# A graph attention layer: the score products as 64-row products, two heads side by side, and an order by pairs of heads

### Which function is being tuned?

```python
h = jnp.maximum(_layernorm(x), 0.0)                    # x: 32 batches of 256 x 512
# graph layer on pe = h, 8 heads of 64, incidence matrix 256 x 256 per batch
def _attn(q, k, v, mask):                              # called twice per batch
    scores = jnp.einsum('bhid,bhjd->bhij', qh, kh) * SCALE
    scores = jnp.where(mask[:, None] > 0, scores, -jnp.inf)
    w = jax.nn.softmax(scores, axis=-1)
    return jnp.einsum('bhij,bhjd->bhid', w, vh)
edge = _ln(_attn(eq, nk, nv, mask_t) + pe)             # eq, nk, nv = linear(pe)
node = _ln(pe + _attn(nq, ek, ev, mask))               # nq = linear(pe), ek, ev = linear(edge)
out  = _ln(node + ffn2(gelu(ffn1(node))))              # 512 -> 2048 -> 512
x = x + out
```

### What was edited?

Q and K are kept as the projection gives them: a pair of heads fills 128 rows, head 0 the lower 64 and head 1 the upper 64. `q_cross` and `k_both`, the DMA that crosses Q and the zeros in `q_hi` go away; a hi or lo part of Q or K is written by two operations on 128 rows for each group in place of four on 64. The scores of a head are three 64-row products in place of two 128-row products, issued alternately for the two heads of a pair into two PSUM banks. All engines go by pairs: in turn p TensorE makes the scores of both heads, weighs the values of pair p-1 and transposes the probabilities of pair p itself, with side pieces at three places. `probs`, `probs_t_hi` and `probs_t_lo` hold two heads.

```diff
 SIDE_PIECES = [
-    ([(0, 0), (0, 1), (1, 0), (1, 1)], []),
-    ([(2, 0)], [(2, 1)]),
-    ([(3, 0)], [(3, 1)]),
-    ([(4, 0)], [(4, 1)]),
-    ([(5, 0)], [(5, 1)]),
-    ([(6, 0)], [(6, 1)]),
-    ([(7, 0)], []),
-    ([(7, 1)], []),
+    ([(0, 0), (0, 1), (1, 0), (1, 1)], [(2, 0)], [(2, 1)]),
+    ([(3, 0)], [(3, 1)], [(4, 0)]),
+    ([(4, 1)], [(5, 0)], [(5, 1)]),
+    ([(6, 0), (6, 1)], [(7, 0)], [(7, 1)]),
 ]
-SIDE_SPLITS = [[0, 1], [], [2], [3], [4], [5], [6], [7]]
+SIDE_SPLITS = [([0, 1], [], [], []), ([], [2], [3], []), ([], [4], [], []), ([], [5, 6], [], [7])]
...
-                at_least(pe_eng, s_exp, g - 1)
+                at_least(pe_eng, s_exp, h.head0 + 2 * p)
                 for t in range(NT):
-                    out, q = scores_ps[u % 2][:, t * N:(t + 1) * N], (slice(None), u, slice(t * P, (t + 1) * P))
-                    mm(out, q_cross[h.slot][q], k_both[h.slot][:, u, :], start=True, stop=False)
-                    last = mm(out, q_hi[h.slot][q], k_both[h.slot][:, u, :], start=False, stop=True)
+                    s = slice(t * P, (t + 1) * P)
+                    for q, k in ((q_hi, k_hi), (q_hi, k_lo), (q_lo, k_hi)):
+                        for a in range(2):
+                            own = slice(a * HD, (a + 1) * HD)
+                            last = mm(scores_ps[a][:, t * N:(t + 1) * N], q[h.slot][own, p, s], k[h.slot][own, p, :],
+                                      start=q is q_hi and k is k_hi, stop=q is q_lo)
...
             def half(h):                                   # TensorE
-                for u in range(H):
...
+                for p in range(PAIRS):
+                    scores(h, p)
+                    side_pieces(h, p, 0)
+                    if p:
+                        weigh_values(h, p - 1)
+                    elif h.before is not None:
+                        weigh_values(h.before, PAIRS - 1)
+                    side_pieces(h, p, 1)
+                    transpose_probs(h, p)
+                    if p:
+                        transpose_heads(h, p - 1)
+                    elif h.before is not None:
+                        transpose_heads(h.before, PAIRS - 1)
+                    side_pieces(h, p, 2)
...
             def half(h):                                   # ScalarE
+                for p in range(PAIRS):
+                    exps(h, p, 0)
+                    side_splits(h, p, 0)
+                    exps(h, p, 1)
+                    side_splits(h, p, 1)
+                    if p:
+                        heads_out(h, p - 1)
+                    elif h.before is not None:
                         heads_out(h.before, PAIRS - 1)
+                    side_splits(h, p, 2)
+                    for a in range(2):
+                        probs_hi(h, p, a)
+                    side_splits(h, p, 3)
...
             def half(h):                                   # VectorE
+                for p in range(PAIRS):
+                    maxima(h, p, 0)
+                    maxima(h, p, 1)
+                    side_splits(h, p, 0)
+                    side_splits(h, p, 1)
+                    if p >= 2:
+                        head_rows(h, p - 2)
                     elif h.before is not None:
+                        head_rows(h.before, PAIRS - 2 + p)
+                    side_splits(h, p, 2)
...
+                    for a in range(2):
+                        probs_lo(h, p, a)
+                    side_splits(h, p, 3)
```

More of the change, by code:

```diff
@@ L68 @@
     SIZE = FF
-    AT_HEADS_BEFORE = {6: 0, 7: 1}
+    AT_PAIRS_BEFORE = {3: (0, 1)}
     AT_GROUPS = {1: 2, 3: 3, 5: 4, 7: 5}
-    AT_HEADS_LAST = {u: 6 + u for u in range(H)}
+    AT_PAIRS_LAST = {p: (6 + 2 * p, 7 + 2 * p) for p in range(PAIRS)}
     AT_END = (14, 15)
@@ L198, in attention_part @@
             w_hi[n], w_lo[n] = place(DC, D), place(DC, D)
-        q_hi = {a: sb(f"q{a}_hi", [P, H, N], F32R) for a in (1, 2)}
-        q_cross = {a: sb(f"q{a}_cross", [P, H, N], F32R) for a in (1, 2)}
-        k_both = {a: sb(f"k{a}_both", [P, H, N], F32R) for a in (1, 2)}
+        q_hi = {a: sb(f"q{a}_hi", [P, PAIRS, N], F32R) for a in (1, 2)}
+        q_lo = {a: sb(f"q{a}_lo", [P, PAIRS, N], F32R) for a in (1, 2)}
+        k_hi = {a: sb(f"k{a}_hi", [P, PAIRS, N], F32R) for a in (1, 2)}
+        k_lo = {a: sb(f"k{a}_lo", [P, PAIRS, N], F32R) for a in (1, 2)}
         pe_t_hi, pe_t_lo = [], []
@@ L351, in store_node @@
                 hold(sp, s_passed["sp"])
[L353 to L360, removed]
             def load_feed(*halves):
@@ L397, in project @@
                 if side.batch == 0:
-                    cross_queries(side)
                     store_pe(2, 0)
                 else:
-                    load_feed(2, 3)
-                    cross_queries(side)
-                    load_feed(4, 5)
+                    load_feed(2, 3, 4, 5)
             def half(h):
@@ L611, in side_piece, with scores @@
                     last.then_inc(s_group, 1)
-            def scores(h, u):
-                g = h.head0 + u
-                if u == 0:
+            def scores(h, p):
+                if p == 0:
                     first = Side(h.att, h.batch, h.par).first
@@ L618, in scores, with transpose_probs, weigh_values @@
                     pe_eng.wait_ge(s_lo, first + 6)
-                    pe_eng.wait_ge(s_q_crossed, 32 * (h.pos + 1))
-                at_least(pe_eng, s_exp, g - 1)
+                at_least(pe_eng, s_exp, h.head0 + 2 * p)
                 for t in range(NT):
-                    out, q = scores_ps[u % 2][:, t * N:(t + 1) * N], (slice(None), u, slice(t * P, (t + 1) * P))
-                    mm(out, q_cross[h.slot][q], k_both[h.slot][:, u, :], start=True, stop=False)
-                    last = mm(out, q_hi[h.slot][q], k_both[h.slot][:, u, :], start=False, stop=True)
-                last.then_inc(s_scores, 1)
[L627 to L638, removed]
+                    s = slice(t * P, (t + 1) * P)
[4 more added lines that the diff above has]
+                                      start=q is q_hi and k is k_hi, stop=q is q_lo)
+                last.then_inc(s_scores, 1)
+            def transpose_probs(h, p):
+                pe_eng.wait_ge(s_exp, h.head0 + 2 * p + 2)
+                for a in range(2):
+                    for j in range(NT):
+                        for t in range(NT):
+                            last = tr(probs_t_ps[a][:, j * N + t * P:j * N + (t + 1) * P],
+                                      probs[:, a, t, j * P:(j + 1) * P], ident[:, :])
+                    last.then_inc(s_probs_t, 1)
+            def weigh_values(h, p):
+                if p == 0:
                     first = Side(h.att, h.batch, h.par).first
@@ L641, in weigh_values @@
                     pe_eng.wait_ge(s_lo, first + GROUPS)
[L642 to L650, removed]
+                at_least(pe_eng, s_heads_t, h.pos * PAIRS + p)
+                for a in range(2):
+                    g = h.head0 + 2 * p + a
+                    pe_eng.wait_ge(s_pt_hi, g + 1)
+                    pe_eng.wait_ge(s_pt_lo, g + 1)
+                    out = heads_ps[:, a * N:(a + 1) * N]
+                    for j in range(NT):
+                        v = v_both[h.slot][:, j, 2 * p + a, :]
+                        mm(out, v, probs_t_hi[:, a, j, :], start=j == 0, stop=False)
+                        last = mm(out, v, probs_t_lo[:, a, j, :], start=False, stop=j == NT - 1)
+                    last.then_inc(s_pv, 1)
             def transpose_heads(h, p):
@@ L676, in bias_product @@
                         d = CH * (n % 2) + c
-                        last = mm(heads_ps[:, :], probs[:, :, :].rearrange("p t n -> p (t n)")[:, d * P:(d + 1) * P],
+                        last = mm(heads_ps[:, :], probs[:, 0, :, :].rearrange("p t n -> p (t n)")[:, d * P:(d + 1) * P],
                                   raw[:, c, :], start=d == 0, stop=d == DC - 1)
@@ L701, in project, with side_pieces @@
                     side_piece(side, j, 1)
+            def side_pieces(h, p, place):
+                if h.side is not None:
+                    for j, c in SIDE_PIECES[p][place]:
+                        side_piece(h.side, j, c)
             def half(h):
-                for u in range(H):
[L705 to L717, removed]
-                    elif h.before is not None:
-                        weigh_values(h.before, H - 2 + u)
-                    if u:
-                        transpose_probs(h, u - 1)
+                for p in range(PAIRS):
[3 more added lines that the diff above has]
+                        weigh_values(h, p - 1)
+                    elif h.before is not None:
+                        weigh_values(h.before, PAIRS - 1)
[3 more added lines that the diff above has]
+                        transpose_heads(h, p - 1)
                     elif h.before is not None:
[L723 to L726, removed]
+                        transpose_heads(h.before, PAIRS - 1)
+                    side_pieces(h, p, 2)
             def drain(h):
```

(124 more changed lines are left out.)

27 lines of the change are left out of this document (3 added, 24 removed).

### What does the profiler show before the change?

One profiled execution on the slowest core, in us unless ns is written; L12 is line 12 of the kernel. 1 busy time (PEld: TensorE's weight loads), 2 busy tenths in 40 slices (PEclk: granted clock), 3 DMA queues, 4 the chain that ended last, 5 costly groups with the idle time before them and its releaser, 6 DMA issues. The chain is left out here.

```text
span 3680.4 us, 66870 instructions
## 1 busy us (share of the span) xinstructions
PE 3480.0 (95%) x21800; PEld 3124.5 (85%) x21800; DVE 2471.8 (67%) x5757; ACT 1805.2 (49%) x4510; POOL 1128.9 (31%) x893
## 2 busy tenths in 40 slices
PE   7899999999999999999999967999999999999998
PEld 6789989899888998989989956888888888888886
DVE  6788888888888888888888862444444444444443
ACT  5677777777777777777777751111111111111110
POOL 1233323333223332333323222333333333333334
PEclk8999999999999999999999978999999999999999
DMA  3122121221222212112122131000000000000000
GB/s 118 44 61 60 48 64 56 58 63 50 62 56 58 62 46 67 56 53 68 50 62 56 51 110 66 35 35 35 34 34 34 34 34 34 34 34 34 34 35 23
DMA packets 147470, 188.50 MB, mean 51 GB/s; under 512 B 9024, under 2 KB 90944, under 8 KB 147136
## 3 DMA queue, kind: packets, MB, share of 16 engines
q1 hardware_dynamic: 147136, 184.34, 16.3%
HBM read 100.43 MB, written 50.33 MB: 41 GB/s over the span
## 5 line engine op out<-in xcount | busy, mean ns | idle before, releaser
L562 PE MATMUL proj_ps<-matrices 128*128 128x256 f32 (+1 forms) x2560 | 824.3, 322 | 57.5 <-DVE k_both L880 42.5
L564 PE MATMUL proj_ps<-matrices 128*128 128x256 f32 (+1 forms) x2560 | 782.7, 306 | 0.0
L563 PE MATMUL proj_ps<-matrices 128*128 128x256 f32 (+1 forms) x2560 | 782.5, 306 | 0.0
L1309 ACT ACTIVATE hid<-hid_ps,b_c 128x512 f32<-128x512 f32 x256 | 176.6, 690 | 1175.4 <-PE hid_ps L1245 1175.4
L1341 DVE CAST hid_hi<-hid 128x512 fp32r<-128x512 f32 x256 | 155.3, 607 | 795.3 <-ACT hid L1309 795.3
L562 PEld LDWEIGHTS proj_ps<-matrices 128*128 128x128 f32 x2560 | 489.3, 191 | 84.8 <-issue 36.3
L564 PEld LDWEIGHTS proj_ps<-matrices 128*128 128x128 f32 x2560 | 489.7, 191 | 21.9
L563 PEld LDWEIGHTS proj_ps<-matrices 128*128 128x128 f32 x2560 | 491.1, 192 | 11.5
L767 ACT ACTIVATE probs<-scores_ps,neg_max 128x256 f32<-128x256 f32 x1024 | 475.7, 473 | 24.4 <-DVE neg_max L899 13.0
L776 ACT ACTIVATE probs_t_hi<-probs_t_ps 128x512 fp32r<-128x512 f32 x512 | 304.7, 595 | 349.7 <-PE probs_t_ps L632 349.7
L899 DVE CUSTOM_DVE_ANT_0 scores_ps<-scores_ps,mask 128x256 f32<-128x256 f32 x1024 | 413.8, 445 | 63.9 <-PE scores_ps L624 59.2
(11 more groups left out here) (103 smaller groups left out, 7283.2 us busy)
## 6 DMA issues: line engine op xcount, KB each, us to landing
q_cross<-q_hi SPq DMA_DIRECT2D x128, 256.0 KB, 3.9
pe<-x SPq DMA_DIRECT2D x32, 512.0 KB, 4.1
pe_rows<-pe SPq DMA_DIRECT2D x32, 512.0 KB, 3.2
pe_again<-pe_rows SPq DMA_DIRECT2D x32, 512.0 KB, 3.9
node_rows<-rows SPq DMA_DIRECT2D x64, 256.0 KB, 2.7
z<-node_rows SPq DMA_DIRECT2D x16, 1024.0 KB, 5.7
xr<-x SPq DMA_DIRECT2D x16, 1024.0 KB, 7.7
out<-xr SPq DMA_DIRECT2D x64, 256.0 KB, 2.0
```

The lines of the kernel that those rows point to most:

```text
L562: mm(out, stat_hi, mov_hi, start=first, stop=False)
L563: mm(out, stat_hi, mov_lo, start=False, stop=False)
L564: return mm(out, stat_lo, mov_hi, start=False, stop=last)
```

### How fast was the old version?

| What | Value |
|---|---|
| Profiled execution, span | 3680.4 us |
| TensorE busy in the whole span | 3480.0 us (95%) |
| TensorE, VectorE, ScalarE busy from 300 to 1000 us, in the attention part | 668.25, 603.00, 515.05 us of 700 |
| Granted TensorE clock there | 0.99 |
| Score matmuls L623, one of the two lines, whole span | x1024, 128x256, 301 ns each to its modelled end |
| TensorE waiting at L562 for the lo parts of K (VectorE L880), 300 to 2000 us | 37.1 us in 52 waits |
| TensorE idle before L623, no releaser shown, 300 to 2000 us | 35.8 us in 12 times |

### What was predicted before the run?

TensorE was taken to set the pace in the attention part. Idle of 4.9 us per half, less 0.7 and 0.5, gave 3.2 to 3.7 us, times 60 halves about 200 us: 3880 us, range 3760 to 4010 us.

### Did it help?

Slower: a run takes 6.6% more time than it did.

The changed kernel takes 3920.91 us (3920.25 to 3924.07), against 3678.2 us for the kernel before in the same comparison: 1.0659 times as long, 95% interval 1.0644 to 1.0674. That is 243 us more.

A forecast was written before the change was run, and what follows sets the result against it.

The forecast's parts named there:

- The chains: TensorE idle per attention half: turn 0 2 us, turn 3 1.3 us, turns 1 and 2 about 0.8 us each.
- The score products: TensorE in attention: 48 half-row matmuls replace 32, two heads side by side, saving about 0.5 us per half.
- The wait for K's lo parts: TensorE's short wait in attention, removed by Q and K splits of two operations: 0.7 us saved per half.
- The sum: Attention part: 3.2 to 3.7 us more per half, times 60 halves, about 200 us slower.
- The other side: In attention, ScalarE and VectorE, relieved of 4 us each per half, hide the chains: 3590 us; chance of faster 0.13.

### Why was the prediction right, and where its sum was off?

**The main cause.** The kernel is slower because, in the order by pairs, ScalarE's exponentials stand ahead of the hi parts (rounded copies) of projection groups that TensorE has already finished. TensorE then waits to use those groups' results or their PSUM banks again, or waits for reductions that VectorE has queued behind their lo parts. When ScalarE alone wrote the finished hi parts before the exponentials, with all products and the orders of TensorE and VectorE unchanged, the kernel took 3700.9 us in place of 3920.9, so 220 of the 243 us came from that one order.

**The chains.** A half goes through its eight heads in four turns of a pair. The forecast was that TensorE would stand idle in turn 0 because projection group 2 needs the split of group 0 into hi and lo parts, which comes after the scores, the maxima and an exponential: 4.7 us against 2.7 us of work, 2 us idle. The trace has 4.63 us against 3.0 us of work and 1.47 us idle in an ordinary half, and 2.8 to 3.8 us in the half at the loop's end, 1.9 us in the mean (97.3 us in 51 times). For turn 3, where group 7 waits for group 5, it was 1.3 us idle and is 0.92. For turns 1 and 2, where the transposes of the heads wait for VectorE's reduction of the pair before, it was about 0.8 us each and is 0.51. So the forecast had 4.9 us and an ordinary half shows 3.4. All four waits are where they were expected, and end on what was expected; a fifth, of 0.9 to 1.6 us ahead of the first scores in the half at the loop's end, was not forecast. With only groups 0 and 1 moved ahead of the first exponential, the wait of turn 0 fell from 1.47 to 0.51 us in an ordinary half and the kernel took 3857.5 us.

**What a wait costs beside its idle time.** This step was missing. The waits are counted from a matmul's modelled end, but the stream stops earlier: in turn 0 from the last start at 1070.04 to the next at 1071.79 are 1.75 us, an ordinary step is 0.12, so 1.63 us are lost and 1.47 are shown. The first step after a wait is longer too (1062.91 to 1063.21 us, 0.30 us where the following ones take 0.23 or 0.24). Three waits more at about 0.2 us each make this about 0.6 us a half. A second count agrees: without the idle time shown, an ordinary half is 32.3 us against 31.2 before, 1.1 us more, and 31.7 us in the kernel that writes the finished hi parts first and has one wait, as the kernel before. So 0.6 us went with the three waits, and 0.5 us stayed.

**The score products.** The forecast was right that both row halves work at once: a pair's 12 products took 0.91 us, and in a kernel that makes one head's scores at a time six products took 0.90. But it had them save 0.5 us a half, "with some loss at the switches". They cost 0.5 us: the loss at the switches, with steps of 0.2 us in place of 0.12, is 0.38 us a pair, which is more than the 0.24 us that two steps fewer save. This is the mis-sized term. It was also a small one.

**The wait for K's lo parts.** The forecast was that the old wait for them, 0.7 us a half, goes. It is gone, but the one of turn 3 has the same lo parts at its end, so in the sum it was right to set one against the other.

**The sum.** An ordinary half grew by 3.8 us: waits 3.4 less 0.7, makes 2.7; what the waits cost beside their idle time about 0.6; products 0.5. The forecast of 3.2 to 3.7 us came from idle time taken too large by 1.5 us and two terms of about 1 and 0.6 us missing or with the wrong sign, which nearly cancelled. The forecast also counted 60 halves where the attention part has 64. That the time came out as close as it did (3921 for 3880 us) is luck; the direction and the main mechanism are not.

**The other side.** The way to a faster kernel, of 3590 us, was said to be that ScalarE and VectorE, relieved of 4 us each a half, run ahead and hide the chains. (Its own terms, 1.7 us in each of 60 halves off 3678 us, give 3576.) They could not: both had the free time (in 700 us ScalarE was busy for 371.60 and VectorE for 447.81, before 515.05 and 603.00), but each works in its written order, and ScalarE stood idle for 1.53 us in front of an exponential while the group behind it was ready. When the finished groups were put first, most of it was hidden. Even then the kernel was at 1.0056 times the time before (1.0039 to 1.0073), not below.

What stays open is the last 20 us or so of that kernel. Its ordinary half takes 32.25 us against 31.95, with a wait of 0.51 us in turn 0 and scores 0.5 us dearer, against a wait of 0.71 us before; this is only argued from the traces, as no run took these out one by one. With the order by heads put back and the side-by-side products kept, the kernel took 3813.3 us, and 3721.5 us once its wait for the exponential of head 7 was shortened (1.50 to 0.34 us) by taking both heads' maxima early. So the old order, too, gave no kernel faster than before with these products in the two forms that were run.

### What carries over to other kernels?

Regrouping work into larger turns lengthens each engine's queue between a result and its use. Walk each queue and ask what stands ahead of work that is already ready: one operation that waits for a late semaphore holds all behind it, and free time on that engine is no cure. Work that another engine's next step needs and that is ready goes ahead of work that is not, and this is a matter of a few moved lines, worth 220 us here. Count a concurrency with its switches: here two steps of 0.12 us saved were outweighed by four steps of 0.2 us in place of 0.12 around a block of six.

### What did the runs show of the hardware that was not expected?

The two row halves paired up although the program listed three products of one head and then three of the other: the trace has them two at a time, and the time (3928.35 us in one run, 1.067 times its kernel before) is that of the alternating order. The Trainium skill, page "TensorE: Matmul & The Clock Gate", section "The mechanism", has matmuls start and end strictly in program order. By that rule only the products at the changes from one head to the other could overlap, three times in the twelve, and the block would have taken nine steps of 0.12 us, 0.36 us more for each pair; the block took 0.91 us, as in the alternating order (1004.10 to 1005.01 against 999.95 to 1000.86). The measurement decides here, though what the hardware does between the two row halves was not looked into further, and the time is that of one run.

Twelve products of 64 rows on both halves and six on one take the same 0.9 us, and each change between 128-row and 64-row products costs about 0.09 us at each of two steps, at the way in and at the way out.

A wait of 1.50 us can cost more than itself through the clock. In the kernel with the order by heads and the pair's products, the granted clock fell to 0.50 from 463 to 465 us behind such a wait, which came one half after a longer one of 3.27 us, and that half took 35.06 us; the next half began with a wait of the same 1.50 us, kept its clock, and took 33.50 us.
